# One stream of 71 feed-forward steps a layer: gate columns beside the shared weights, routing inside the stream, scatter and gathers beside the second-half tiles

**Profile.** One profiled execution on the slowest core, in us unless ns is written; L12 is line 12 of the kernel. 1 busy time (PEld: TensorE's weight loads), 2 busy tenths in 40 slices (PEclk: granted clock), 3 DMA queues, 4 the chain that ended last, 5 costly groups with the idle time before them and its releaser, 6 DMA issues. The chain is left out here.

```text
span 2043.3 us, 32026 instructions
## 1 busy us (share of the span) xinstructions
PE 1813.2 (89%) x9426; PEld 1568.1 (77%) x9426; DVE 1225.2 (60%) x1820; ACT 859.1 (42%) x1382; POOL 710.3 (35%) x488
## 2 busy tenths in 40 slices
PE   7769899498799998995968999999949979999898
PEld 5457777388799997994646888888748869999797
DVE  2267776533488888553646454545443368888655
ACT  1233332121499998220224232323212269999621
POOL 0033332332255554220006343535342235555322
PEclk9979999699899999997999999999969989999999
DMA  8964442288422421567782303030038932232264
GB/s 288 274 212 159 151 140 78 84 291 298 163 81 82 135 82 62 162 199 282 204 229 83 114 31 113 31 113 31 26 105 312 328 112 76 92 131 77 72 196 164
DMA packets 175683, 299.30 MB, mean 146 GB/s; under 512 B 15234, under 2 KB 67074, under 8 KB 173314
## 3 DMA queue, kind: packets, MB, share of 16 engines
q1 hardware_dynamic: 131458, 248.13, 36.1%
q0 software_dynamic: 10368, 33.56, 5.1%
q10 hardware_dynamic: 33792, 16.78, 2.8%
HBM read 183.86 MB, written 114.56 MB: 146 GB/s over the span
## 5 line engine op out<-in xcount | busy, mean ns | idle before, releaser
L1637 POOL TENSOR_TENSOR m_gu_lo<-m0w_gu,m_gu_hi 128x704 fp32r<-128x704 f32 x80 | 145.6, 1821 | 145.5 <-ACT m_gu_hi L1460 145.5
L1637 POOL TENSOR_TENSOR m_gu_lo<-m1w_gu,m_gu_hi 128x704 fp32r<-128x704 f32 x80 | 145.8, 1824 | 143.6 <-ACT m_gu_hi L1460 143.6
L1460 ACT ACTIVATE m_gu_hi<-m0w_gu 128x704 fp32r (+1 forms) x160 | 125.9, 789 | 22.1 <-PE m0e_gu_ps L99 19.1
L1460 ACT ACTIVATE m_gu_hi<-m1w_gu 128x704 fp32r (+1 forms) x160 | 126.0, 789 | 21.5 <-PE m1e_gu_ps L99 17.0
L1540 DVE TENSOR_TENSOR m_gu_lo<-m0w_gu,m_gu_hi 128x704 fp32r<-128x704 f32 x80 | 104.7, 1310 | 31.8 <-ACT m_gu_hi L1460 30.0
L1540 DVE TENSOR_TENSOR m_gu_lo<-m1w_gu,m_gu_hi 128x704 fp32r<-128x704 f32 x80 | 105.0, 1314 | 29.9 <-ACT m_gu_hi L1460 28.3
L1619 POOL DMA_INDIRECT sorted_rows<-m_src,m_slot x64 | 61.8, 965 | 158.9 <-DMA m_src<-xn 135.8
L97 PE MATMUL t_s_ps<-t_a_hi,t_x_hi 128*128 128x512 f32 x256 | 107.0, 418 | 8.6 <-DVE t_a_lo L854 4.5
L97 PE MATMUL t_q_ps<-t_wq_hi,t_x_hi 128*128 128x512 f32 x256 | 102.8, 402 | 6.2 <-ACT t_qsq L734 4.6
L97 PE MATMUL t_o_ps<-t_v_hi,t_p_hi 128*128 128x512 f32 x256 | 105.3, 411 | 1.7 <-DVE logits L899 1.4
L97 PE MATMUL m0e_gu_ps<-m_gu_hi,m0e_xT 128*128 128x352 f32 x312 | 104.6, 335 | 1.6 <-POOL m_gu_lo L1637 1.6
(11 more groups left out here) (352 smaller groups left out, 5278.4 us busy)
## 6 DMA issues: line engine op xcount, KB each, us to landing
expert_rows<-m_y SPq DMA_DIRECT2D x78, 256.0 KB, 2.0
v<-p_v_st SPq DMA_DIRECT2D x64, 256.0 KB, 4.2
a<-p_a_st ACTq DMA_DIRECT2D x64, 256.0 KB, 5.4
a_raw<-a SPq DMA_DIRECT2D x32, 512.0 KB, 6.3
v_raw<-v SPq DMA_DIRECT2D x32, 512.0 KB, 7.6
m_src<-xn SPq DMA_DIRECT2D x64, 256.0 KB, 4.7
m_res<-x SPq DMA_DIRECT2D x64, 256.0 KB, 3.8
m0w_gu<-in_gu SPq DMA_DIRECT2D x9, 1408.0 KB, 7.6
```

Source lines behind the costliest of these rows:

```text
L1460: act.activation(gu_hi[:, c], gu_raw(e, c), ACT.Copy).then_inc(s_guhi, 1)
L1637: pool.tensor_tensor(gu_lo[:, c], gu_raw(e, c), gu_hi[:, c].bitcast(F32), ALU.subtract).then_inc(s_gulo[0], 1)
```

**Timings so far.**

- median of 3 runs: 2054.29 us (2049.94 to 2061.73)
- profiled execution: 2044.95 us, span 2043.3 us
- TensorE busy: 1813.2 us (89%)
- VectorE busy: 1225.2 us (60%)
- ScalarE busy: 859.1 us (42%)
- GpSimd busy: 710.3 us (35%)
- mean granted TensorE clock: 0.952

**Reference program.**

```python
x = x + xattn(layernorm(x), ctx)              # 16 heads of 128, context of 64 rows
h = layernorm(x)
probs = softmax(h @ gate_w.T)                 # 8 experts
topk_p, topk_i = top_k(probs, 2)
comb = (one_hot(topk_i, 8) * topk_p[..., None]).sum(axis=1)
y  = sum_e comb[:, e] * ((silu(h @ w1[e].T) * (h @ w2[e].T)) @ w3[e])   # expert width 352
sh = (silu(h @ sw1.T) * (h @ sw2.T)) @ sw3.T                            # shared width 704
x = x + y + sh
```

**Change tried.**

`attend` loses the gate part: no transposes of the normalised result, no gate products, no logits, and the waits between them and other work. `route`, the three passes and the barriers between them are replaced by `feed_forward`, one block of 71 unrolled steps: tiles 0 to 15 with the first half of the shared expert, tiles 0 to 9 with the second half, 39 routed blocks, tiles 10 to 15 with the second half. The gate's 8 columns are appended to the shared gate and up weights (4 each, so a product is 356 wide instead of 352 in the first 16 steps). The routing chain runs on VectorE in steps 15 to 18, the rank products on TensorE in step 17 (two products of prefix sums, instead of 16). The scatter reads its own staged copies of the rows (4 buffers) and starts when the slots are there, in the second-half steps before the routed ones; the first sorted rows are loaded behind it. Expert weights are loaded in steps 2 to 19. All gathers run in the last six steps, ten pairs of buffers deep; the ten tiles done early get their expert results there and are stored. `act_gate` and `hidden` have one buffer instead of two. The diff, cut to its core (of `feed_forward` only new lines are shown):

```diff
-                for c in range(KC):
-                    mm = pe.transpose(xt_ps[:, c, :], xn2[:, c * P:(c + 1) * P], ident[:])
-                mm.then_inc(s_xt2, 1)
-
-            def gate_products(t):
-
-                pe.wait_ge(s_xT2, t + 1)
-                if isinstance(t, int) and t == 0:
-                    pe.wait_ge(s_gatew, 16)
-                for c in range(KC):
-                    mm = pe.matmul(o_ps[:, 0:E], xT2[:, c, :], gate_sb[:, c, :], start=(c == 0), stop=(c == KC - 1))
-                mm.then_inc(s_gate, 1)
-
             def step(t, j, b, left):
 
                 jn, bn = (j + 1) % TB, b + (j + 1) // TB
-                first = isinstance(t, int) and t == 0
                 if left >= 2:
                     if normed:
                         queries(t + 1, jn)
                     scores(t + 1, jn, bn, 0)
                 prob_transposes(t)
-                if not first:
-                    result_transposes(t - 1)
                 if left >= 2:
                     scores(t + 1, jn, bn, 1)
-                if not first:
-                    gate_products(t - 1)
                 if left >= 3:
                     transposes(t + 2)
                 outputs(t, j, b)
...
+AHEAD = 10
+STEP_F = NT
+STEP_E = NT + AHEAD
+STEP_L = STEP_E + MAX_BLOCKS
+STEPS = STEP_L + NT - AHEAD
+RANK_STEP = NT + 1
+GL = E // 2
+LAST_V = MAX_BLOCKS + 2
+FIRST_SLOT, SECOND_SLOT, LAST_SLOT = E - 2, E - 1, 0
+STAGED = 4
+ROWS = 10
...
+def fresh(n):
+    if n == 0:
+        return 0
+    if n == STEP_F:
+        return 1
+    return n - STEP_E + 2 if STEP_E <= n <= STEP_L else None
...
+def tile_at(n):
+    return n if n < STEP_F else n - STEP_F if n < STEP_E else n - STEP_L + AHEAD
+def late_tiles(n):
+    i = n - STEP_L - 1
+    return () if i < 0 else range(2 * i, 2 * i + 2)
+GATHERS = [m for n in range(STEP_L, STEPS) for m in (
+    (*late_tiles(n), tile_at(n)) if n == STEPS - 1 else (tile_at(n), *late_tiles(n)))]
+assert sorted(GATHERS) == list(range(NT))
...
+            def load_rows(n):
+                after(sp, s_xt, n - 1)
+                if routed(n):
+                    for i in range(STAGED):
+                        sp.wait_ge(s_scatter[i], 32 * (NT // STAGED))
+                    a, m = sorted_d, n - STEP_E
+                else:
+                    a, m = xn_d, tile_at(n)
+                sp.dma_start(src[:, n % 2], row_tile(a, m)).then_inc(s_src[n % 2], 16)
...
+            def load_staged(m):
+                after(sp, s_scatter[m % STAGED], 32 * (m // STAGED))
+                sp.dma_start(staged[:, m % STAGED], row_tile(xn_d, m)).then_inc(s_staged[m % STAGED], 16)
+            def weights(n):
+                if n == 0:
+                    sp.dma_start(w_gu[:, SECOND_SLOT], gu[E + 1]).then_inc(s_second, 16)
+                    load_down(SECOND_SLOT, s_second, E + 1)
+                if 2 <= n < 14 and n % 2 == 0:
+                    load_expert(n // 2 - 1)
+                if n == 14:
+                    sp.wait_ge(s_gulo[0], 2)
+                    sp.wait_ge(s_gulo[1], 2)
+                    sp.wait_ge(s_dlo, FC)
+                    load_expert(FIRST_SLOT)
+                if n == RANK_STEP + 2:
+                    sp.wait_ge(s_dlo, 2 * FC)
+                    sp.wait_ge(s_blocks, 1)
+                    load_expert(SECOND_SLOT)
+                late = n - (STEP_E + NT + 2)
+                if late in (0, 1):
+                    half = slice(late * KC // 2, (late + 1) * KC // 2)
+                    sp.dma_start(w_gu[:, LAST_SLOT, half], gu[E + 1][:, half]).then_inc(s_last, 16)
+                if late == 2:
+                    load_down(LAST_SLOT, s_last, E + 1)
...
+            def gate_up(n, chunks):
+                v = fresh(n)
+                if 0 in chunks:
+                    pe.wait_ge(s_xTl, n + 1)
+                    after(pe, s_gate, n - 1)
+                    after(pe, s_h, n - 1)
+                width = F + GL if n < NT else F
+                if n == 0 and 0 in chunks:
+                    pe.wait_ge(s_gatelo, 1)
+                for c in chunks:
+                    if v is not None:
+                        pe.wait_ge(s_gulo[c % 2], 2 * v + c // 2 + 1)
...
+                        mm = matmul3(pe, gu_ps[:, n % 2, k, 0:width], xT[:, n % 2, c, :], xT_lo[:, n % 2, c, :],
+                                     gu_hi[:, c, k, 0:width], gu_lo[:, c, k, 0:width], c == 0, c == KC - 1)
+                    mm.then_inc(s_gu_used, 1)
+            def ranks_product():
+                pe.wait_ge(s_const, 6)
+                pe.wait_ge(s_either, 1)
+                pe.matmul(rank_ps, earlier_r[:], either_r[:], start=True, stop=False)
+                pe.matmul(rank_ps, ones_r[:], before_r[:, 0:NT, :], start=False, stop=True).then_inc(s_ht, 1)
+                pe.matmul(count_ps, ones_r[:], before_r[:, NT, :], start=True, stop=True).then_inc(s_rank, 1)
...
+            for n in range(STEPS):
+                if n == RANK_STEP + 1:
+                    pe.wait_ge(s_ranked, 1)
+                if n + 1 < STEPS:
+                    gate_up(n + 1, range(1))
+                hidden_transposes(n)
+                if n + 2 < STEPS:
+                    transposes(n + 2)
+                if n + 1 < STEPS:
+                    gate_up(n + 1, range(1, KC))
+                down(n)
...
+            def logits_copy(n):
+                act.wait_ge(s_gu_used, KC * (n + 1))
+                act.activation(logits[:, n, :].rearrange("p (k e) -> p k e", k=2), gu_ps[:, n % 2, :, F:F + GL],
+                               ACT.Copy).then_inc(s_logits, 1)
...
+            def route_sums():
+                chain(dve.scalar_tensor_tensor(left, chosen[:, 0], -4.0, probs, ALU.mult, ALU.add))
+                choose(1, left)
+                chain(dve.tensor_tensor(sums[0][:, HALO:], chosen[:, 0], chosen[:, 1], ALU.add))
+                for i in range(4):
+                    a, b = sums[i % 2], sums[1 - i % 2]
+                    if i == 0:
+                        dve.tensor_copy(either_r[:], a[:, HALO:])
+                    chain(dve.tensor_tensor(b[:, HALO:], a[:, HALO:], a[:, HALO - (1 << i):HALO + NT - (1 << i)],
+                                            ALU.add))
+                dve.tensor_copy(before_r[:], sums[0][:, HALO - 1:]).then_inc(s_either, 1)
+            def route_slots():
+                dve.wait_ge(s_rank, 1)
+                dve.tensor_copy(ranks.rearrange("p t e -> p (t e)"), rank_ps)
+                chain(dve.tensor_scalar(count, count_ps, float(P - 1), None, ALU.add))
+                dve.sem_inc(s_ranked, 1)
+                chain(dve.tensor_copy(count_i[:], count))
+                chain(dve.tensor_scalar(count_i[:], count_i[:], ~(P - 1) & 0xffff, None, ALU.bitwise_and))
+                chain(dve.tensor_copy(count, count_i[:]))
+                end = count
+                for i, d in enumerate((1, 2, 4)):
+                    dve.tensor_copy(ends[i][:, 0:d], end[:, 0:d])
+                    chain(dve.tensor_tensor(ends[i][:, d:E], end[:, d:E], end[:, 0:E - d], ALU.add))
+                    end = ends[i]
+                chain(dve.tensor_tensor(rest, end, count, ALU.subtract))
+                chain(dve.tensor_tensor(row, ranks, rest.unsqueeze(1).to_broadcast([P, NT, E]), ALU.add))
+                for k in range(2):
+                    chain(dve.tensor_tensor(equal, row, chosen[:, k], ALU.mult))
+                    chain(dve.tensor_reduce(slot_f[:, k], equal, AX, ALU.add))
+                dve.tensor_copy(slot[:], slot_f).then_inc(s_slot, 1)
...
+            def gathered(m, residual):
+                g = GATHERS.index(m)
+                dve.wait_ge(s_rows[g % ROWS], 32 * (g // ROWS + 1))
+                dve.scalar_tensor_tensor(part[:, 0], rows[:, g % ROWS, 0], weight[:, 0, m:m + 1], residual,
...
+                dve.wait_ge(s_part, g + 1)
+                return dict(in0=rows[:, g % ROWS, 1], scalar=weight[:, 1, m:m + 1], in1=part[:, 0], op0=ALU.mult,
+                            op1=ALU.add)
+            def last_result(n):
+                i = n - STEP_L
+                m, par = tile_at(n), n % 2
+                dve.wait_ge(s_res[par], 16 * ((STEP_E + 1 - par) // 2 + i // 2 + 1))
+                dve.scalar_tensor_tensor(out=part[:, 1], **gathered(m, res[:, par])).then_inc(s_comb, 1)
+                dve.wait_ge(s_comb, GATHERS.index(m) + 1)
+                dve.wait_ge(s_d_used, FC * (n + 1))
+                dve.wait_ge(s_store[par], 16 * (n // 2))
+                dve.tensor_tensor(y[:, par], part[:, 1], y_ps[:, par], ALU.add).then_inc(s_y, 1)
+            def late_result(f):
+                dve.wait_ge(s_lateres[f % FAR], 16 * (f // FAR + 1))
+                after(dve, s_latestore[f % FAR], 16 * (f // FAR))
+                ins = dve.scalar_tensor_tensor(out=late_out[:, f % FAR], **gathered(f, late_res[:, f % FAR]))
+                ins.then_inc(s_comb, 1)
+                dve.wait_ge(s_comb, GATHERS.index(f) + 1)
```

(206 more changed lines are left out.)

807 lines of the change are left out of this document (289 added, 518 removed).

**Forecast.** TensorE was taken to bound the kernel. Savings of 36 + 18 us in attention, 40 at the feed-forward starts and 46 in the streams sum to 140 us, so 1914 us; predicted 1915 us, between 1885 and 1960.

**After the run.** The kernel now needs 3.6% less time.

The changed kernel takes 1979.85 us (1975.49 to 1981.72, 4 runs) against 2052.11 us before: ratio 0.9637, 95% interval 0.96 to 0.9673. The profiled executions span 1978.5 and 2043.3 us. The forecast was 1915 us, so 72 us were gained where it asked for 137.

What follows compares the result with a forecast made beforehand.

Steps and rivals of the forecast that it cites:

- TensorE bounds the kernel, a step costs 6.66 us: Routed stretch: TensorE is busy for all of 200 us, 40 instructions to a step, so a step costs 6.66 us.
- Attention loses 36 us in layer 0 and 18 in layer 1: Attention, 15 tiles: waiting, transposes and gate products go, saving 36 us in layer 0 and 18 us in layer 1.
- The start of the feed-forward shrinks from 34 us to an estimated 14: Last attention result to first shared product: 34 us become an estimated 14, saving 20 us a layer, 40 in all.
- Routing inside the stream costs about 3 us: Feed-forward stream: 3 us charged for rank products waiting for VectorE.
- The scatters fit, but for 5 us: Before the routed steps: 32 scatters at 1.29 us are 41 us against about 37 us of cover; 5 us charged.
- a few: Feed-forward stream: a few us charged for contention, beside 5 us for each of two exposed queues.
- The gathers fit, but for 5 us: End of a layer: 32 gathers are 41 us beside six last steps of 40 us; 5 us charged.
- The charge for the half clock: Feed-forward stream: 3 us charged for the clock's start and the wider products together.
- The rival, 1.1 us lost in each of 142 steps by straight-line code and single buffers: Both streams: coupling four engines costs 1.1 us a step, 156 us lost, 2070 us; held unlikely, slower given 0.04.

**Why the forecast of 1915 us missed the measured 1980 us.**

The main cause: the change put 32 scatters ahead of the routed steps and 32 gathers into the last six steps of a layer. Both chains outlast the TensorE work beside them, and in those two places TensorE loses 23 and 21 us in layer 0. The forecast charged 5 us each. With the scatters left out the kernel took 1929.5 us instead of 1979.9, with the gathers left out 1948.2: 50 and 32 us over the two layers, and the forecast was 65 us off.

**TensorE bounds the kernel, a step costs 6.66 us: right.** Routed steps take 6.65 us after, with TensorE busy for 200 of 200 us.

**Attention loses 36 us in layer 0 and 18 in layer 1: right in layer 0, too small in layer 1.** The last attention result of layer 0 comes 34.4 us earlier (377.94 to 343.52). The step there went from 15.95 us (259.36 to 275.31, distance between the transpositions of the probabilities; 15.83 us in most steps) to 13.33 us (241.64 to 254.97): 2.5 to 2.6 us each, where 1.24 us of waiting, 0.4 us of transposes and 0.8 us of gate products had been summed to 2.4. In layer 1 the stretch from the last feed-forward product to the last attention result fell by 23.5 us, and a step went from 25.3 to 23.4 us: 1.9 us, where 18 us over 15 tiles are 1.2.

**The start of the feed-forward shrinks from 34 us to an estimated 14: nearly right.** It is 17 us (last attention result at 343.5, first product at 360.5); 3.3 us of it are the wait for the low half of the first weights on GpSimd. It is 17 us in layer 1 too, so 34 of the 40 us came. With attention, the two layers gained 91.5 us where 94 were forecast: two misses, one too low and one too high, cancel in part.

**Routing inside the stream costs about 3 us: right.** TensorE waits 1.34 us for the counts and 1.45 us for the low part of the hidden rows, and the step with the rank products takes 10.3 instead of 6.7 us. Products wider by 4 columns make a step 0.13 us longer, 2 us a layer.

**The scatters fit, but for 5 us: wrong, and the length of the chain is the step that failed.** The forecast took 32 issues at 1.29 us = 41 us against 37 us of cover. The cover was right (slots at 497.5, rows wanted at 535.2), and so was the price of an issue (1.27 us). Two things were left out. Twelve of the sixteen tiles wait for a copy into one of four buffers; a buffer is free only when its scatters have landed, and the refill stands in SyncE's queue between waits for TensorE's results. GpSimd's three waits for copies, 13.5 us, stretch the chain to 53 us. And behind the last issue come the landing (3.6 us) and the load of the sorted rows (2.9 us in the run in which ScalarE's queue issues the loads of the normalised rows, where TensorE waits for nothing else).

With 16 scatters and all copies the kernel took 1955.8 us, with 32 scatters and no further copies 1957.6, with neither 1929.5. Taking away either one gives back half. Two limits of about 41 us each, issues and copies, would do that. So would the DMA engines, which the forecast priced at "a few" us: they are 89% to 92% busy at 314 to 335 GB/s in all three runs with scatters, and the time goes with the bytes moved (56.5 us for 18.2 MB, 44.6 for 14.0, 43.8 for 14.7). In the run without further copies TensorE took the sorted rows without a wait and had lost its time to a wait of 8.2 us for a row load, which speaks for the traffic there. That the scatters with their copies cost the 23 us is shown; how it divides between issues, copies and traffic is not.

The Trainium skill, page "DMA: Bandwidth & Descriptors", section "Anatomy of one DMA — SWDGE (gpsimd) path", gives a DMA issued by GpSimd a fixed cost of about 2.0 us, most of it completion, plus its bytes at 436 GB/s; for a tile of 256 KB that is an estimate of 2.6 us. The trace shows 3.6 us from the end of the last scatter's issue to GpSimd's release, 1.0 us more, with the DMA engines 43% busy in those microseconds (550.0 to 554.1).

**TensorE's waits name another culprit.** The profile after puts 68.5 us on loads of normalised rows, 18 waits, 21 us of them at the starts of the two layers. The others stood in SyncE's queue among refills of the copies and the expert's load. Issued from ScalarE they are on time, steps run at 6.65 us, and the kernel gains 6 us: TensorE then waits 21.9 us at once, for the first sorted rows. Nor is it the 2.1 MB load of the last expert, although one wait of 8.2 us stands right behind it: issued three steps later it changes nothing (1979.0 us).

**The gathers fit, but for 5 us: wrong.** The forecast set 41 us of issues against "six steps of 40 us". But one step's gate and up products are already done when the last routed product ends (836.3 us), and the last two steps lack transpositions and products ahead: from the first gather's issue at 837.5 us, undisturbed steps would end at 866.6, which is 29 us. Besides, the forecast looked at the length of the chain alone and not at the order on VectorE, where a result waits for its gathers ahead of the low part of the hidden rows that TensorE needs; and the next row loads wait for that result on SyncE. These are two limits of equal length. With half the gathers the kernel took 1976.2 us; with the row loads on ScalarE 1973.5 us, and with VectorE's order changed as well (results combined one step later, behind the low part) 1975.3 us, although TensorE then ended layer 0 9.2 us earlier: VectorE, waiting for gathers, ended at 884.7 us in place of 884.8. With all three edits it took 1957.5 us. Without any gather, but in the old order, it took 1948.2 us: the gathers account for 12.8 of the 21.3 us of layer 0, and 8.5 us of the loss were still there.

**The charge for the half clock was too small.** 3 us were set aside, for the start and the wider products together. Behind each of the streams' waits of 3.3 to 9.9 us the products ran at the lower of the two clocks for some microseconds, at 0.63 instead of 0.39 us or at 0.49 instead of 0.32 us (the last nine of each layer among them); behind two waits of 2.5 and 2.9 us they did not. The mean granted clock is 0.85 and 0.79 in the two stretches of loss. This is part of the 23 and 21 us. Ahead of step 20 the stream lost about 10 us more, where the clock, the wider products and the ranks had been charged 6.

**The rival, 1.1 us lost in each of 142 steps by straight-line code and single buffers, is refuted:** routed steps run at 6.65 us each, against 6.67 before, and those with the wider products at 6.78.

What stays open: the division of the scatters' 23 us between issues, copies and DMA traffic, and how much of the 44 us a layer a kernel with the full computation could get back. With the row loads on ScalarE such a kernel gained 6 us; deeper staging of the rows wasn't tried.

**What to carry to other kernels.**

When work is moved beside other work, lay the moved chain out from its first input to the use of its last output: issues, buffers that refill only on completion, landing, the load behind it, and the bytes against what the DMA engines already carry. Count the cover in work that is really left at that point, not in whole steps. Where halving a suspected chain gains half or nothing, look for a second limit of the same length (a refill loop, the order on an engine in program order) or for one that both share (DMA traffic) before the suspect is dropped. The run with both edits tells a second limit; the trace must show that what TensorE waited for is what was suspected. And a wait that the profile puts on a load may show only where a blocked queue lets it surface: move that load to another queue, and see where the wait goes.

**What the runs showed of the hardware that wasn't expected.**

Most indirect DMAs cost GpSimd 1.24 to 1.29 us (0.94 to 0.99 us, and 0.30 us ahead of it), with the DMA engines 94% busy in the scatters' stretch after as with 60% in the gathers' stretch before (860 to 925 us). Some gathers after, with the engines 81% busy, took up to 1.45 us; 32 in a row take 40.4 us as scatters and 42.9 us as gathers. In the run without further copies, traffic made a row load take some 14 us, against a median of 4.7 us from issue to landing in the changed kernel, and the scatters issued beside it kept their price. Each scaling or sum of a gathered 128 x 512 tile takes VectorE 0.69 to 0.78 us, and with them VectorE is busy for 34 of the last 52 us of a layer, almost as much as TensorE's own 35.6 us there.
